# New engine orders in a gated cross-attention and expert layer: GpSimd's weight splits moved, last products tile by tile

**Trace summary.** The page is one execution under the profiler, slowest core; times in us unless marked ns, Lnnn a source line. Parts: engine busy times, 40 slices in busy tenths (PEclk is TensorE's granted clock), DMA queues, the critical chain, the costliest instruction groups (busy, mean ns, idle before and its releaser), DMA issues.

```text
span 107.5 us, 2353 instructions; the slowest of 8 cores (103.8 to 107.5 us)
## 1 busy us (share of the span) xinstructions
PE 96.1 (89%) x936; PEld 79.6 (74%) x936; DVE 58.0 (54%) x169; ACT 43.9 (41%) x89; POOL 33.8 (31%) x65
## 2 busy tenths in 40 slices
PE   5947799999999999999899909999999999999940
PEld 2316577677687677887569708999999999999940
DVE  4003640863820607689623990969675266978630
ACT  0400545642767273532576015183470046574200
POOL 6300220995034759900799930000200000000000
PEclk9999999999999999999999999999999999999999
DMA  1999999410000000000000000000000000000031
GB/s 28 156 256 319 337 267 335 125 43 0 0 6 0 0 0 12 0 0 6 0 3 0 6 0 0 0 0 0 0 0 6 0 0 0 0 6 0 26 113 60
DMA packets 5227, 5.67 MB, mean 53 GB/s; under 512 B 864, under 2 KB 4832, under 8 KB 5216
## 3 DMA queue, kind: packets, MB, share of 16 engines
q1 hardware_dynamic: 3984, 4.07, 12.6%
q10 hardware_dynamic: 1232, 1.45, 5.0%
HBM read 5.00 MB, written 0.52 MB: 51 GB/s over the span
## 4 chain that ended last, share of the span: by engine, by line
PE 70%; DVE 15%; DMA 8%; POOL 1%; issue 1%; DVEq 0%; SPq 0%
PE psum L309 22%; PE psum L333 10%; PE psum L319 9%; DMA xin<-in_x 8%; PE psum L359 8%; PE psum L381 5%; PE psum L463 5%; DVE best_of L763 4%; PE psum L364 3%; DVE maxima L717 3%; PE psum L444 2%; PE psum L471 2%; DVE maxima L716 2%; DVE xn L704 2%; PE psum L389 1%; DVE stats L696 1%
## 5 line engine op out<-in xcount | busy, mean ns | idle before, releaser
L716 DVE TENSOR_REDUCE maxima<-psum 128x2 f32<-128x256 f32 x16 | 6.7, 421 | 16.3 <-PE psum L364 16.3
L550 ACT ACTIVATE scratch<-psum 128x768 f32<-128x768 f32 x16 | 12.1, 810 | 6.7 <-PE psum L389 6.7
L891 POOL TENSOR_SCALAR_AFFINE_SELECT scratch<-scratch 128x256 f32<-128x256 f32 x32 | 11.8, 407 | 9.1 <-ACT scratch L550 9.1
L927 POOL TENSOR_TENSOR norm<-norm,minus_half 128x2 f32<-128x2 f32 x4 | 2.8, 695 | 29.0 <-DVE norm L701 29.0
L381 PE MATMUL psum<-q,k 32*128 32x128 f32 (+1 forms) x128 | 10.9, 356 | 0.3
L717 DVE TENSOR_REDUCE maxima<-psum 128x2 f32<-128x512 f32 x16 | 10.9, 682 | 0.0
L381 PEld LDWEIGHTS psum<-q,k 32*128 32x128 f32 x128 | 7.2, 183 | 3.8 <-issue 1.6
L598 ACT ACTIVATE scratch<-psum,bi_sb 128x256 f32<-128x256 f32 x16 | 6.5, 478 | 7.7 <-PE psum L309 6.5
L309 PE MATMUL psum<-aT_hi,wb_hi 128*128 128x256 f32 x32 | 9.3, 291 | 0.0
L309 PE MATMUL psum<-x2T_hi,wi_hi 128*128 128x256 f32 x32 | 9.3, 290 | 0.0
L333 PE MATMUL psum<-w_hi,h_hi 128*128 128x256 f32 x32 | 9.1, 284 | 0.0
(11 more groups left out here) (104 smaller groups left out, 216.8 us busy)
## 6 DMA issues: line engine op xcount, KB each, us to landing
wi_in<-in_wiT SPq DMA_DIRECT2D x2, 512.0 KB, 13.4
w_in<-in_w2T SPq DMA_DIRECT2D x1, 1024.0 KB, 15.3
cin<-in_ctxT SPq DMA_DIRECT2D x2, 256.0 KB, 8.4
xin<-in_x SPq DMA_DIRECT2D x2, 256.0 KB, 9.4
wb_in<-in_bT ACTq DMA_DIRECT2D x1, 512.0 KB, 12.9
out<-x SPq DMA_DIRECT2D x4, 128.0 KB, 1.8
wk<-in_wkT ACTq DMA_DIRECT2D x1, 256.0 KB, 7.8
wv<-in_wvT ACTq DMA_DIRECT2D x1, 256.0 KB, 8.7
```

What stands on the lines that cost most here:

```text
L550: nc.scalar.activation(probs[:, n % PROB_SLOTS, 2 * half:2 * half + 2, :], score_banks(fill)[:, :, 0:EDGE], ACT.Exp, scale=SCALE).then_inc ...
L716: v.tensor_reduce(maxima[n % 2][:, 0, at], ps[:, :, 0:P], AX.X, ALU.max, negate=True)
L891: p_.affine_select(out=blk, in_=blk, pattern=[[0, T], [1, P]], compare_op=ALU.is_ge, fill=0.0, base=0, channel_multiplier=-1).then_inc(mas ...
```

**Starting point.**

| quantity | value |
|---|---|
| device time, median of 3 runs | 110.5 us (109.49 to 110.56) |
| profiled execution, its own time | 109.17 us |
| its span (slowest core, core 7) | 107.5 us (all cores: 103.8 to 107.5) |
| TensorE matmul busy | 96.1 us, 89% |
| TensorE weight load busy | 79.6 us, 74% |
| VectorE busy | 58.0 us, 54% |
| ScalarE busy | 43.9 us, 41% |
| GpSimd busy | 33.8 us, 31% |
| chain that ended last | TensorE 70%, VectorE 15%, DMA 8%, GpSimd 1% |

**Reference program.**

```python
def _L0_xattn_ref(q, k, v, wq, wk, wv, wo):
    NHEADS, HEAD_DIM = 16, 16
    xq = (q @ wq.T).reshape(bsz, seqlen, NHEADS, HEAD_DIM).transpose(0, 2, 1, 3)
    xk = (k @ wk.T).reshape(bsz, seqlen, NHEADS, HEAD_DIM).transpose(0, 2, 1, 3)
    xv = (v @ wv.T).reshape(bsz, seqlen, NHEADS, HEAD_DIM).transpose(0, 2, 1, 3)
    scores = jnp.einsum('bhqd,bhkd->bhqk', xq, xk) / math.sqrt(HEAD_DIM)
    causal = jnp.tril(jnp.ones((seqlen, seqlen), dtype=bool))
    scores = jnp.where(causal[None, None], scores, -jnp.inf)
    attn = jax.nn.softmax(scores.astype(jnp.float32), axis=-1).astype(xq.dtype)
    out = jnp.einsum('bhqk,bhkd->bhqd', attn, xv)
    return out.transpose(0, 2, 1, 3).reshape(bsz, seqlen, NHEADS * HEAD_DIM) @ wo.T

def _L0_ffn_ref(hidden_states, wi, bi, wo, bo, lora_A, lora_B, gate_w, gate_b):
    # E = 8 experts, rank 16, TOP_K = 2, D_FF = 1024
    logits = jnp.einsum('bsd,ed->bse', hidden_states, gate_w) + gate_b
    scores = jax.nn.softmax(logits, axis=-1)
    top_v, top_i = jax.lax.top_k(scores, TOP_K)
    val_sum = top_v.sum(axis=-1)
    out = jnp.zeros_like(hidden_states)
    for e in range(E):
        count = (top_i == e).sum(axis=-1).astype(hidden_states.dtype)
        gate = count * val_sum
        inter = (jnp.einsum('bsd,fd->bsf', hidden_states, wi) + bi
                 + jnp.einsum('bsr,fr->bsf', jnp.einsum('bsd,rd->bsr', hidden_states, lora_A[e]), lora_B[e]))
        h = jax.nn.relu(inter)
        expert_out = jnp.einsum('bsf,df->bsd', h, wo) + bo
        out = out + gate[..., None] * expert_out
    return out

x = x + jnp.tanh(g_xattn[0]) * _L0_xattn_ref(_layernorm(x), ctx_1024, ctx_1024, wq, wk, wv, wo)
x = x + jnp.tanh(g_ffn[0]) * _L0_ffn_ref(_layernorm(x), wi, bi, wo, bo, lora_A, lora_B, gate_w, gate_b)
```

**Patch.** The lists of all engines but the sync engine's stores are reordered. On GpSimd the two low parts `w2_low(2)` and `w2_low(3)` and `wb_low(1)`, which ran after `causal_probs(7)`, are moved ahead of `causal_probs(4)` and `causal_probs(6)`. TensorE computes `q` ahead of the second half of `v`, `k` of batch 1 after `S` 1, and `AV` 5 ahead of `lga` 0. VectorE takes batch 1's second normalisation ahead of batch 0's hidden rows. The query weights and batch 1's context change DMA queues. In the very last `down` step the products go tile by tile, so that the first token tile is complete six products before the end and not three.

```diff
@@ -49,16 +49,16 @@
 
 
 STEPS = [
-    ("k", 0), ("v", 0, 0), ("xT", 0), ("v", 0, 1), ("q", 0), ("k", 1), ("S", 0), ("xT", 1), ("S", 1), ("mT", 0), ("ST", 0),
-    ("v", 1, 0), ("mT", 1), ("S", 2), ("v", 1, 1), ("S", 3), ("mT", 2), ("ST", 1), ("q", 1), ("ST", 2), ("AV", 0), ("S", 4),
-    ("mT", 3), ("ST", 3), ("AV", 1), ("AV", 2), ("S", 5), ("mT", 4), ("AV", 3), ("ST", 4), ("oT", 0, 0), ("oT", 0, 1),
-    ("S", 6), ("nT", 0), ("mT", 5), ("S", 7), ("wo", 0), ("mT", 6), ("ST", 5), ("mT", 7), ("ST", 6), ("x2T", 0), ("AV", 4),
-    ("ST", 7), ("lga", 0), ("base", 0, 0), ("base", 0, 1), ("AV", 5), ("AV", 6), ("AV", 7), ("aT", 0), ("oT", 1, 0),
-    ("oT", 1, 1), ("base", 0, 2), ("up1", 0, 0), ("up1", 0, 1), ("nT", 1), ("up2", 0, 0), ("up2", 0, 1), ("wo", 1),
-    ("up1", 0, 2), ("base", 0, 3), ("up1", 0, 3), ("up2", 0, 2), ("x2T", 1), ("down", 0, 0), ("up2", 0, 3), ("lga", 1),
-    ("base", 1, 0), ("base", 1, 1), ("down", 0, 1), ("aT", 1), ("base", 1, 2), ("base", 1, 3), ("up1", 1, 0), ("up1", 1, 1),
-    ("up1", 1, 2), ("up2", 1, 0), ("up2", 1, 1), ("up1", 1, 3), ("down", 0, 2), ("up2", 1, 2), ("down", 0, 3), ("up2", 1, 3),
-    ("down", 1, 0), ("down", 1, 1), ("down", 1, 2), ("down", 1, 3),
+    ("k", 0), ("v", 0, 0), ("xT", 0), ("q", 0), ("v", 0, 1), ("S", 0), ("xT", 1), ("S", 1), ("mT", 0), ("ST", 0), ("mT", 1),
+    ("k", 1), ("S", 2), ("v", 1, 0), ("ST", 1), ("v", 1, 1), ("S", 3), ("mT", 2), ("AV", 0), ("ST", 2), ("mT", 3), ("q", 1),
+    ("ST", 3), ("AV", 1), ("S", 4), ("AV", 2), ("S", 5), ("mT", 4), ("AV", 3), ("ST", 4), ("oT", 0, 0), ("oT", 0, 1),
+    ("S", 6), ("mT", 5), ("nT", 0), ("S", 7), ("wo", 0), ("mT", 6), ("ST", 5), ("mT", 7), ("AV", 4), ("ST", 6), ("x2T", 0),
+    ("ST", 7), ("AV", 5), ("lga", 0), ("base", 0, 0), ("base", 0, 1), ("AV", 6), ("AV", 7), ("aT", 0), ("oT", 1, 0),
+    ("oT", 1, 1), ("base", 0, 2), ("nT", 1), ("up1", 0, 0), ("wo", 1), ("base", 0, 3), ("up1", 0, 1), ("up2", 0, 0),
+    ("up1", 0, 2), ("x2T", 1), ("up2", 0, 1), ("up2", 0, 2), ("up1", 0, 3), ("lga", 1), ("base", 1, 0), ("down", 0, 0),
+    ("base", 1, 1), ("aT", 1), ("up2", 0, 3), ("base", 1, 2), ("base", 1, 3), ("up1", 1, 0), ("up1", 1, 1), ("up1", 1, 2),
+    ("up2", 1, 0), ("up1", 1, 3), ("up2", 1, 1), ("down", 0, 1), ("up2", 1, 2), ("down", 0, 2), ("up2", 1, 3),
+    ("down", 0, 3), ("down", 1, 0), ("down", 1, 1), ("down", 1, 2), ("down", 1, 3),
 ]
 
@@ -279,9 +279,10 @@
 
         @block.sync
         def _(sp):
-            for b in range(NB):
-                sp.dma_start(cin[:, :, b * SEQ:(b + 1) * SEQ], c_cols[b]).then_inc(c_loaded[b], 16)
-                sp.dma_start(xin[:, T * b:T * (b + 1), :], x_rows[b]).then_inc(x_loaded[b], 16)
+            sp.dma_start(cin[:, :, 0:SEQ], c_cols[0]).then_inc(c_loaded[0], 16)
+            sp.dma_start(xin[:, 0:T, :], x_rows[0]).then_inc(x_loaded[0], 16)
+            sp.dma_start(wq[:], by_rows(wqT)).then_inc(wq_loaded, 16)
+            sp.dma_start(xin[:, T:2 * T, :], x_rows[1]).then_inc(x_loaded[1], 16)
             sp.dma_start(wo[:], by_rows(woT)).then_inc(wo_loaded, 16)
             for i in range(DK):
                 sp.dma_start(wi_in[:, i:i + 1, :], by_rows(wiT[i * P:(i + 1) * P])).then_inc(wi_loaded[i], 16)
@@ -325,15 +326,18 @@
                 if i == 0:
                     for k in range(banks):
                         wait_free(pe, ("result", b, k))
-                for j in range(2):
+
+                by_tile = n == NB * PAIRS - 1
+                parts = [(j, t) for t in range(T) for j in range(2)] if by_tile else [(j, t) for j in range(2) for t in range(T)]
+                for j, t in parts:
                     slot, c = slots_of(n).start + j, 2 * i + j
-                    pe.wait_ge(h_ready, c + 1 + CHUNKS * b)
-                    for t in range(T):
-                        for k, (a, w) in enumerate(((h_hi, 0), (h_hi, 1), (h_lo, 0))):
-                            last = mm(result(b, t), a[:, slot, t * P:(t + 1) * P], w2[w][:, c, :],
-                                      start=(c == 0 and k == 0 and t < banks), stop=True, skip_group_check=True)
-                        if c == CHUNKS - 1 and t + banks >= T:
-                            last.then_inc(full_sem(("result", b, t % banks)), 1)
+                    if t == 0:
+                        pe.wait_ge(h_ready, c + 1 + CHUNKS * b)
+                    for k, (a, w) in enumerate(((h_hi, 0), (h_hi, 1), (h_lo, 0))):
+                        last = mm(result(b, t), a[:, slot, t * P:(t + 1) * P], w2[w][:, c, :],
+                                  start=(c == 0 and k == 0 and t < banks), stop=True, skip_group_check=True)
+                    if c == CHUNKS - 1 and t + banks >= T:
+                        last.then_inc(full_sem(("result", b, t % banks)), 1)
                 if i < PAIRS - 1:
                     last.then_inc(down_done, 1)
 
@@ -612,36 +616,36 @@
 
             act.dma_start(wk[:], by_rows(wkT)).then_inc(wk_loaded, 16)
             act.dma_start(wv[:], by_rows(wvT)).then_inc(wv_loaded, 16)
-            act.dma_start(wq[:], by_rows(wqT)).then_inc(wq_loaded, 16)
+            act.dma_start(cin[:, :, SEQ:2 * SEQ], c_cols[1]).then_inc(c_loaded[1], 16)
             act.dma_start(ab_in[:], by_rows(abT)).then_inc(ab_loaded, 16)
             act.dma_start(wb_in[:], by_rows(bT)).then_inc(wb_loaded, 16)
 
+            xT_rows(0)
             keys(0, 0)
+            queries(0)
+            values(0)
             keys(0, 1)
-            xT_rows(0)
-            values(0)
-            queries(0)
-            keys(1, 0)
             split_ab()
             split_wi(0)
             split_wi(1)
+            rows(0)
+            xT_rows(1)
+            exps(0)
+            rows(1)
+            split_wi(2)
+            keys(1, 0)
             keys(1, 1)
-            xT_rows(1)
-            rows(0)
-            exps(0)
-            values(1)
-            rows(1)
-            gate_tanh()
-            split_wi(2)
             split_wi(3)
             exps(1)
+            values(1)
             rows(2)
-            queries(1)
-            exps(2)
             sums(0)
             rows(3)
+            exps(2)
+            queries(1)
             exps(3)
             sums(1)
+            gate_tanh()
             sums(2)
             rows(4)
             sums(3)
@@ -650,32 +654,32 @@
             rows(5)
             rows(6)
             exps(5)
+            sums(4)
             rows(7)
+            exps(6)
             x2T_hi_rows(0)
-            exps(6)
             exps(7)
-            sums(4)
             sums(5)
             sums(6)
             sums(7)
+            aT_hi_rows(0)
+            att_rows(1)
+            relu(0, 0)
             router_exp(0)
-            aT_hi_rows(0)
-            relu(0, 0)
             relu(0, 1)
-            att_rows(1)
+            relu(0, 2)
+            x2T_hi_rows(1)
             h_high(0, 0)
-            relu(0, 2)
             relu(0, 3)
+            aT_hi_rows(1)
+            router_exp(1)
             h_high(0, 1)
-            x2T_hi_rows(1)
             h_high(0, 2)
-            aT_hi_rows(1)
-            h_high(0, 3)
             relu(1, 0)
-            router_exp(1)
             relu(1, 1)
             relu(1, 2)
             relu(1, 3)
+            h_high(0, 3)
             h_high(1, 0)
             h_high(1, 1)
             h_high(1, 2)
@@ -849,33 +853,33 @@
             x2T_lo_rows(0)
             router(0)
             biases()
-            aT_lo_rows(0)
             divide(1, 0)
             divide(1, 1)
-            gate(0)
+            aT_lo_rows(0)
+            residual(1)
+            layer_norm(x1, 1, xn2_ready)
             hidden_rows(0, 0)
+            x2T_lo_rows(1)
             hidden_rows(0, 1)
             h_low(0, 0)
-            residual(1)
-            layer_norm(x1, 1, xn2_ready)
             hidden_rows(0, 2)
-            x2T_lo_rows(1)
-            h_low(0, 1)
             router(1)
             aT_lo_rows(1)
+            gate(0)
+            h_low(0, 1)
             hidden_rows(0, 3)
+            gate(1)
+            hidden_rows(1, 0)
             h_low(0, 2)
             h_low(0, 3)
-            gate(1)
-            hidden_rows(1, 0)
             hidden_rows(1, 1)
             h_low(1, 0)
             hidden_rows(1, 2)
             h_low(1, 1)
             hidden_rows(1, 3)
             h_low(1, 2)
+            finish(0)
             h_low(1, 3)
-            finish(0)
             finish(1)
 
         @block.gpsimd
@@ -941,32 +945,32 @@
             p_.tensor_copy(ones_row[:], v_ones[:, 0:P]).then_inc(consts, 1)
             rstd(0)
             rstd(1)
+            causal_probs(0)
             ab_low()
+            w2_high(0)
+            w2_high(1)
+            w2_high(2)
             wi_low(0)
             wb_high(0)
-            wi_low(1)
+            wb_high(1)
             wb_low(0)
-            w2_high(0)
-            causal_probs(0)
             causal_probs(1)
             causal_probs(2)
-            w2_high(1)
-            wb_high(1)
```

(14 more changed lines are left out.)

**Estimate beforehand.** TensorE, busy for 89% of the span, was taken to bound the kernel. The terms -2.5 - 0.3 + 0.9 + 0.4 + 0.2 - 0.2 = -1.5 us gave 109.0 us, range 107.3 to 110.8 us.

**After the run.** Faster: a run takes 6.2% less time than it did.

The changed kernel takes 103.4 us (103.36 and 103.40 us) against 110.5 us before; the ratio of the means (103.4 and 110.2 us) is 0.938, with a 95% interval of 0.926 to 0.950. The gain is 6.8 us, between 5.5 and 8.2 us by the interval. Left out of all numbers are executions in which one die took over 1% longer than the other at a lower granted clock, most of them near 0.83, and those more than 1.5% above their kernel's fastest. In the profiled execution the cores' spans are 98.9 to 101.7 us, where they were 103.8 to 107.5 us.

A forecast was written before the change was run, and what follows sets the result against it.

The forecast's parts named there:

- the main cause: Router of batch 0: VectorE's small cast takes 3.83 us, held back by GpSimd's three wide low parts; alone 0.2 us.
- the start: First steps, q and scores: 0.9 us slower for q, plus 0.4 us for row maxima.
- the tail: End of the kernel: tile-by-tile products give 0.2 us.
- The wait itself: TensorE's wait for batch 0's router before an AV step: the whole 2.5 us comes back.
- the second normalisation: TensorE's 0.37 us for the second normalisation: about 0.3 us goes.
- the attention step moved ahead of the logits: AV 5 ahead of the logits: only AV 7 then waits for their bank; part of the 2.5 us gain.
- The danger that was named: GpSimd delivers masks 4 to 7 about 2 us late, the start costs 2 us: about 111.3 us; no separate chance given.
- q follows xT directly: At the start, q begins at about the same time and the values come later: 0.9 us slower.
- row maxima: Early scores start earlier but wait for the row maxima in places: 0.4 us slower.
- The claim under the sum: TensorE, from 13 us to the last product: idle only about 3.3 us, so a new order wins only its waits.
- Batch 1: The nearer wo, x2T and router steps of batch 1: may cost 0.2 us.

The follow-up runs named there:

- these two score steps were freed alone: Kernel before with q of batch 1 moved ahead of ST 1 and AV 1 ahead of ST 3, in TensorE's list alone: 108.9 us, ratio 1.001.
- the two other series: The follow-up experiments' two series, each beside its own kernel before, averaging 109.0 us in both; the changed kernel was measured in neither.

**Why the prediction was wrong.**

The time was forecast at 109.0 us, 1.5 us faster, with a range from 107.3 us; measured were 103.4 us. The direction and the largest cause were right. The size was not: the main cause was worth more than its wait, the start and the tail were mis-sized, and the gain of two score steps was in no term.

**Main cause.** In the kernel before, GpSimd ran three wide subtractions (low parts of weights) behind the last mask, and VectorE's tiny router operations were held up until they had ended: on three of eight cores a cast took 3.83 us where it takes 0.17 us without them, on the other five it took 1.35 us and the two tensor-tensor operations behind it 2.5 us in place of 0.26 us. TensorE waited 2.5 us for the router, since an attention step needed its PSUM bank. Moving GpSimd's list alone took the old kernel from 109.0 to 105.2 us; putting back that list alone took the new kernel from 103.4 to 107.6 us, with 1.2 us of waiting for a mask in it. It is about 4 of the 6.8 us. The prediction named the cast alone; with the list put back the cast took 0.16 us and a tensor-tensor operation ahead of it up to 3.4 us, so it is not the cast as such.

**The wait itself (forecast 2.5 us, and 0.3 us at the second normalisation).** This held: the stretch with the router (from the output projection of batch 0 to its transposed LoRA inputs) lost 2.9 us when GpSimd's list alone was moved. One detail failed: the attention step moved ahead of the logits was also given as a reason. With GpSimd's old list and all other new orders the stretch kept 17.7 of its 18.0 us, and TensorE waited 2.0 us for the router and 1.2 us for a mask. The new TensorE order needs the GpSimd order to be worth anything there. The danger that was named, masks 4 to 7 about 2 us late behind seven low parts, did not come: with GpSimd's new list alone TensorE waited for no mask, and the early stretch stayed at 35.3 us.

**What the sum left out: the clock behind the wait.** TensorE's granted clock fell to half, 1.2 GHz, for a stretch on 51 of 88 cores of the kernel before, in the profile right behind the wait. Those cores took 106.5 us, the others 105.0 us, and since the slowest of eight cores counts, it was such a core in all eleven executions. With GpSimd's list moved none of 32 cores had the dip. I put the other 0.9 us of the GpSimd move's 3.8 us (109.0 - 105.2 - 2.9) down to it. It could have been seen ahead: three of the eight cores in the profile before had a mean clock of 0.982 to 0.984, and only the slowest core's own page, which had no dip, was read.

**The start (forecast 1.3 us slower: 0.9 us because q follows xT directly, 0.4 us for row maxima).** This step failed. The 0.9 us is there: q waits 0.8 us for xT, and the step xT now lasts 1.5 us where it had lasted 0.6 us. But the stretch from the first transposes of xT to the output projection took 35.1 us instead of 35.3 us, as the steps ST 1 and ST 3, which took 1.85 us each, take 1.21 and 1.04 us in the new order; nothing in the sum stood for that. But a step's length is no price by itself there: when these two score steps were freed alone, they gave up 0.9 and 0.8 us, the steps behind them took 1.4 and 0.2 us more, in part while waiting for ScalarE, and the kernel took 108.9 us against 109.0 us. That other engines set the early part, so that a loss vanishes there like a gain, would explain both; it was not tried by itself.

**The claim under the sum: TensorE idle for only 3.3 us.** This failed. It was read from busy time, which counts a matmul until its modelled end, so a step that stalls between products looks busy. The step ST 6 took 2.1 us from its start to that of the next step where an unhindered one takes 1.05 us; 0.37 us of that is booked as the next step's wait, the other 0.7 us nowhere. The Trainium skill, "Perfetto Trace Analysis", section "Summary: the profiler window per engine type", says that the end of a TensorE instruction is an estimate; the rows here agree. Because of it, the move of AV 4 ahead of ST 6 was in no term of the sum. With GpSimd's list alone moved ST 6 and ST 7 take 1.93 and 1.70 us, in the changed kernel 1.15 and 1.27 us, and that stretch is 1.0 us shorter. Putting AV 4 back behind ST 6 lengthened the cores from 100.2 to 101.5 us, but of the 1.35 us that TensorE lost there 0.8 us was a wait for ScalarE, whose new list takes AV 4's result first; so how the 1.0 us divides between TensorE's order and ScalarE's is open.

**The last products tile by tile (forecast 0.2 us).** The mechanism was named, the size was wrong: this alone shortened the tail from 4.0 to 2.9 us. Computing the first tile three products earlier moves it by 0.36 us, but it also keeps the two last stores apart. In the old order the last eight packets of the last store start only when an 8 KB instruction packet ends, on all eight cores, and in the new order none does; that this packet is what held them up was not tried by itself. In the time alone this is within the noise (108.7 against 109.0 us); it shows on the cores that had no clock dip (104.0 against 105.0 us).

**Batch 1 (forecast 0.2 us slower).** The direction was right and the size a little large: the stretch from aT of batch 0 to the last product took 37.6 us, where it had taken 37.5 us.

Put together: 2.9 us of waits and 0.9 us of clock by GpSimd's list, 1.0 us each by the tail and by the shorter score steps ST 6 and ST 7, 0.2 us at the start, less 0.1 us in batch 1, is 5.9 us, within the 5.5 to 8.2 us that were measured; against the 109.0 us of the two other series the changed kernel's 103.4 us is 5.6 us less. The forecast had 1.5 us.

**What to carry to other kernels.**

A wait of 2 us on TensorE can cost more than itself: the 51 of 88 cores with a clock dip took 1.5 us longer than the others on average. So look at the granted clock of every core, not only of the slowest, and add what the dip costs. Don't take TensorE's idle time from its busy time; compare how long the same step takes from its start to the next step's start in different places, and a step at twice its shortest time holds a hidden wait. Long GpSimd tensor operations belong where no small VectorE cast or tensor-tensor operation is on the path; and a saving on one TensorE step can be given back at the next, so it counts only when the whole stretch gets shorter.

**What was not expected of the hardware.**

- On three of eight cores the cast was blocked through three GpSimd instructions in a row (59.03 to 62.80 us; it ended at 62.84 us), not only through the one that ran when it began; on the other five it got through behind the first (1.35 us). GpSimd's masks at 54.7 to 59.0 us left VectorE's router operations at 0.09 to 0.25 us each.
- All eight cores of the profiled execution waited 2.2 to 2.6 us on TensorE for the router; the clock was halved right behind it on three and not on five, with the same program.
- An 8 KB packet of the instruction queue, which takes 0.4 to 1.4 us in the kernel before, starts 1.2 to 1.6 us behind the last VectorE operation. The last eight packets of the last store start as it ends on all eight cores of the kernel before, and on no core of the kernels with the tile order.
